# First feed-forward of a macaron block: casts and subtractions of the projections one group later, first statistics two groups ahead

**Profiler page.** How to read it: one execution, slowest core, us unless ns; L and a number is a source line. 1 busy time by engine, 2 the same in 40 slices (tenths; PEclk the granted TensorE clock), 3 DMA queues, 4 the chain that set the end, 5 groups by cost and what they waited for, 6 DMA issues and landing times. The chain is left out here.

```text
span 3044.7 us, 50766 instructions
## 1 busy us (share of the span) xinstructions
PE 2607.9 (86%) x14188; PEld 2101.3 (69%) x14188; DVE 2318.7 (76%) x7838; ACT 1589.6 (52%) x2065; POOL 1465.0 (48%) x972
## 2 busy tenths in 40 slices
PE   4999899899478889788988488888788888799999
PEld 3777777777356777667776367767677766688888
DVE  4677777777278888878888878888788888466666
ACT  2444444544256666556665256666566665244443
POOL 0232232322477777667776367777677775000000
PEclk7999999999789999999999789999899999899999
DMA  3354554544811111321112131111421111121221
GB/s 90 102 152 130 150 150 123 159 135 129 249 28 42 42 42 42 98 96 42 42 42 55 41 121 37 35 42 42 129 75 36 37 42 38 34 63 62 62 62 55
DMA packets 231285, 239.54 MB, mean 79 GB/s; under 512 B 43856, under 2 KB 176976, under 8 KB 230736
## 3 DMA queue, kind: packets, MB, share of 16 engines
q1 hardware_dynamic: 231248, 239.10, 27.5%
HBM read 142.43 MB, written 96.60 MB: 79 GB/s over the span
## 5 line engine op out<-in xcount | busy, mean ns | idle before, releaser
L1515 ACT ACTIVATE relus<-zp 128x1024 f32<-128x1024 f32 x512 | 522.6, 1022 | 351.1 <-PE zp L1420 337.9
L1420 PE MATMUL zp<-ik,iq 128*128 128x512 f32 x2048 | 598.6, 424 | 51.0 <-DMA iq<-iq_scratch 42.4
L1420 PEld LDWEIGHTS zp<-ik,iq 128*128 128x128 f32 x2048 | 377.0, 197 | 177.4 <-ACT relus L1515 68.1
L1431 PE MATMUL pt<-ident,pr 128*128 128x128 f32 x1024 | 186.8, 311 | 172.3 <-ACT pr L1530 142.0
L1405 PE MATMUL op<-v,pTh 128*128 128x256 f32 x1024 | 321.4, 314 | 0.2
L1607 POOL TENSOR_TENSOR u<-u,relus 128x1024 f32<-128x1024 f32 x128 | 305.2, 2385 | 18.9 <-POOL u L1604 0.8
L1604 POOL TENSOR_TENSOR u<-u,relus 128x1024 f32<-128x1024 f32 x128 | 304.8, 2381 | 10.0
L1602 POOL TENSOR_TENSOR u<-u,tie 128x1024 f32<-128x1024 f32 x128 | 307.1, 2399 | 0.0
L1431 PEld LDWEIGHTS pt<-ident,pr 128*128 128x128 f32 x1024 | 127.1, 155 | 256.2 <-ACT pr L1530 169.2
L1406 PE MATMUL op<-v,pTl 128*128 128x256 f32 x1024 | 295.5, 289 | 0.0
L1407 PE MATMUL op<-v,pTh 128*128 128x256 f32 x1024 | 293.8, 287 | 0.0
(11 more groups left out here) (208 smaller groups left out, 7100.2 us busy)
## 6 DMA issues: line engine op xcount, KB each, us to landing
iq<-iq_scratch SPq DMA_DIRECT2D x128, 256.0 KB, 3.9
qT<-qT_scratch SPq DMA_DIRECT2D x64, 256.0 KB, 3.7
kT<-kT_scratch SPq DMA_DIRECT2D x64, 256.0 KB, 4.8
v<-v_scratch SPq DMA_DIRECT2D x32, 512.0 KB, 9.5
xaa<-in_x SPq DMA_DIRECT2D x16, 512.0 KB, 3.6
xra<-in_x SPq DMA_DIRECT2D x16, 512.0 KB, 4.5
csa<-in_cs_t SPq DMA_DIRECT2D x16, 512.0 KB, 3.8
x_scratch<-xoa SPq DMA_DIRECT2D x16, 512.0 KB, 3.2
```

Source lines behind the costliest of these rows:

```text
L1420: ins = pe.matmul(zp[:, n % 2, k * KN:(k + 1) * KN], iq[:, part, head, :], ik[:, keys], start=(part == 0), stop=(part == 1))
L1431: ins = pe.transpose(pt[:, k * P:(k + 1) * P], pr[:, keys], w.ident[:])
L1515: act.activation(relus[:, head, keys], zp[:, n % 2, :], ACT.Relu).then_inc(relu_set, 1)
```

**Starting point.**

| what | value |
| --- | --- |
| median of 3 executions | 3047.7 us (3044.53 to 3049.52) |
| profiled execution | 3046.54 us, span 3044.7 us |
| busy: PE, DVE, ACT, POOL | 2607.9, 2318.7, 1589.6, 1465.0 us |
| first rotation product of a pass, in two passes that follow each other | at 330.90 and 377.86 us: one group takes 46.96 us |
| GpSimd: ql, vl and iql subtractions, mean of one | 2510, 2484 and 2387 ns |
| ScalarE: cast of 128x1024 (qh, vh), mean of one | 1058 and 1051 ns |
| DVE waits for TensorE ahead of the first two rotation products after 374 us | 2.69 and 2.68 us |
| `hh` cast and `hl` subtraction of DVE without a neighbour on GpSimd | 0.42 and 0.69 us |

**Reference program.**

```python
x = x + 0.5 * ffn(layernorm(x))        # F = 1024, gelu, one expert, times its router probability
x = x + attention(layernorm(x))        # rope on Q and K, 4 index heads, the 64 best keys of 2048 for each row
x = x + 0.5 * ffn(layernorm(x))

def ffn(x):
    p = softmax(x @ Wr.T)[:, 7:8]
    return (gelu(x @ W1[7] + b1[7]) @ W2[7] + b2[7]) * p
```

**Modification.** The high casts and low subtractions of queries, keys and values of group `g-2`, and the index queries' subtraction, are all made in pass `g` after the exponential of the router, in one row; before, they were spread over up and down phase of passes `g-1` and `g`. GpSimd makes each subtraction in two halves, and begins after the low part of the transposed input is set. All stores of a group stand together, in pass `g+2`. The statistics for the first normalisation of group `g+2` are made in pass `g` between the last residual and the values, and ScalarE normalises after hidden blocks 1 and 3 in place of 6 and 7.

```diff
--- before.py
+++ after.py
@@ -398,20 +398,22 @@
                     sp.dma_start(d.v[part, :, bass.ds(tile, RT), :], f32(t[:])).then_inc(v_stored, 16)
                 sp.dma_start(d.iw[:, bass.ds(tile, RT), :], vf[:, :, D:D + IH]).then_inc(v_stored, 16)
 
+            def store_projected(g):
+                store_i(g)
+                store_v(g)
+                store_q(g)
+                store_k(g)
+
             def body(g, before=2, more=2):
                 if before > 1:
                     load_cs(g - 1)
-                    store_v(g - 2)
-                    store_k(g - 2)
                 if more > 1:
                     load_xa(g + 2)
-                if before > 0:
-                    store_q(g - 1)
+                if before > 1:
+                    store_projected(g - 2)
                 store_xo(g)
                 if more > 0:
                     load_xr(g + 1)
-                if before > 0:
-                    store_i(g - 1)
 
             load_xa(0)
             load_xr(0)
@@ -424,12 +426,8 @@
             body(NG - 2, more=1)
             body(NG - 1, more=0)
             load_cs(NG - 1)
-            store_v(NG - 2)
-            store_k(NG - 2)
-            store_q(NG - 1)
-            store_i(NG - 1)
-            store_v(NG - 1)
-            store_k(NG - 1)
+            store_projected(NG - 2)
+            store_projected(NG - 1)
             sp.wait_ge(q_stored, NG * 2 * DC * 16)
             sp.wait_ge(k_stored, NG * 2 * DC * 16)
             sp.wait_ge(i_stored, NG * (4 * DC + 2) * 16)
@@ -594,6 +592,11 @@
                 act.activation(ikh[:], hp[0:ID, 0, :], ACT.Identity, bias=w.bikc[:]).then_inc(ikh_set, 1)
                 act.activation(ikf[:], hp[0:ID, 0, :], ACT.Identity, bias=w.bikc[:]).then_inc(i_read, 1)
 
+            def projected_high(g):
+                values_high(g)
+                rotated_high(g, 0)
+                rotated_high(g, 1)
+
             def ffn(g, before=2, last=False):
                 act.activation(table[:], w.epsilon[:, 0:1], ACT.Gelu)
                 act.wait_ge(router_done, g + 1)
@@ -604,17 +607,15 @@
                         act.wait_ge(hl_set, g * FC + f - 1)
                     act.activation(hf[:, f % 2, :], hp[:, f % 2, :], ACT.Gelu,
                                    bias=w.b1c[:, f:f + 1]).then_inc(hf_set, 1)
-                    if f == 0 and before > 1:
-                        values_high(g - 2)
-                    if f == 1 and before > 1:
-                        rotated_high(g - 2, 1)
-                    if f >= FC - 2 and not last:
+                    if f in (1, 3) and not last:
                         act.wait_ge(rstd_set, g + 2)
-                        normalise(xa, shift, rstd, xn, xn_set, range(2 * (f - FC) + 4, 2 * (f - FC) + 6))
+                        normalise(xa, shift, rstd, xn, xn_set, range(f - 1, f + 1))
                 if not last:
                     split_high(g + 1, tp, xT_done, xTh, xTh_set)
                 act.wait_ge(rx_set, g + 1)
                 act.activation(re[:], rx[:], ACT.Exp).then_inc(re_set, 1)
+                if before > 1:
+                    projected_high(g - 2)
 
             def second_normalise(g, half):
                 act.wait_ge(rstd2_set, 2 * g + half + 1)
@@ -624,8 +625,6 @@
                 if before > 0:
                     split_high(g - 1, yT, yT_done, yTh, yTh_set)
                 ffn(g, before, last)
-                if before > 0:
-                    rotated_high(g - 1, 0)
                 second_normalise(g, 0)
                 if before > 0:
                     index_queries(g - 1, 0)
@@ -642,14 +641,11 @@
                 body(g)
             body(NG - 1, last=True)
             split_high(NG - 1, yT, yT_done, yTh, yTh_set)
-            values_high(NG - 2)
-            rotated_high(NG - 2, 1)
-            rotated_high(NG - 1, 0)
+            projected_high(NG - 2)
             for c in range(DC):
                 index_queries(NG - 1, c)
             index_keys(NG - 1)
-            rotated_high(NG - 1, 1)
-            values_high(NG - 1)
+            projected_high(NG - 1)
 
         @block.gpsimd
         def _(pool):
@@ -670,46 +666,53 @@
 
             def rotated_low(g, which):
                 pool.wait_ge(qh_set, 2 * g + which + 1)
-                pool.tensor_tensor(ql[:, which, :, :], rot[:, which, :, :], f32(qh[:, which, :, :]),
-                                   ALU.subtract).then_inc(ql_set, 1)
+                for c in range(DC):
+                    ins = pool.tensor_tensor(ql[:, which, c, :], rot[:, which, c, :], f32(qh[:, which, c, :]),
+                                             ALU.subtract)
+                ins.then_inc(ql_set, 1)
 
             def values_low(g):
                 pool.wait_ge(vh_set, g + 1)
-                pool.tensor_tensor(vl[:], vf[:, :, 0:D], f32(vh[:]), ALU.subtract).then_inc(vl_set, 1)
+                for r in range(0, RT, 2):
+                    ins = pool.tensor_tensor(vl[:, r:r + 2, :], vf[:, r:r + 2, 0:D], f32(vh[:, r:r + 2, :]),
+                                             ALU.subtract)
+                ins.then_inc(vl_set, 1)
 
             def index_low(g):
                 pool.wait_ge(iqh_set, (g + 1) * DC)
                 pool.wait_ge(i_read, g * NI + DC)
                 if later(g):
                     pool.wait_ge(i_stored, g * (4 * DC + 2) * 16)
-                pool.tensor_tensor(iql[:], iqf[:], f32(iqh[:]), ALU.subtract).then_inc(iql_set, 1)
-
-            def body(g, before=2, last=False):
+                for c in range(DC):
+                    ins = pool.tensor_tensor(iql[:, c, :], iqf[:, c, :], f32(iqh[:, c, :]), ALU.subtract)
+                ins.then_inc(iql_set, 1)
+
+            def projected_low(g):
+                index_low(g)
+                values_low(g)
+                rotated_low(g, 0)
+                rotated_low(g, 1)
+
+            def body(g, before=2, more=2):
                 if before > 1:
-                    values_low(g - 2)
-                if not last:
-                    first_std(g + 1)
-                if before > 1:
-                    rotated_low(g - 2, 1)
-                if before > 0:
-                    rotated_low(g - 1, 0)
+                    if more > 0:
+                        pool.wait_ge(xTl_set, (g + 2) * DC)
+                    projected_low(g - 2)
                 second_std(g, 0)
                 second_std(g, 1)
-                if before > 0:
-                    index_low(g - 1)
+                if more > 1:
+                    first_std(g + 2)
 
             first_std(0)
+            first_std(1)
             body(0, before=0)
             body(1, before=1)
-            with pool.Fori(2, NG - 1) as g:
+            with pool.Fori(2, NG - 2) as g:
                 body(g)
-            body(NG - 1, last=True)
-            values_low(NG - 2)
-            rotated_low(NG - 2, 1)
-            rotated_low(NG - 1, 0)
-            index_low(NG - 1)
-            rotated_low(NG - 1, 1)
-            values_low(NG - 1)
+            body(NG - 2, more=1)
+            body(NG - 1, more=0)
+            projected_low(NG - 2)
+            projected_low(NG - 1)
 
         @block.vector
         def _(dve):
@@ -816,18 +819,20 @@
                     dve.wait_ge(i_stored, g * (4 * DC + 2) * 16)
                 dve.tensor_tensor(ikl[:], ikf[:], f32(ikh[:]), ALU.subtract).then_inc(ikl_set, 1)
 
-            def body(g, before=2, last=False):
+            def first_stats(g):
+                dve.wait_ge(xa_loaded, (g + 1) * 16)
+                if later(g):
+                    dve.wait_ge(xn_set, g * RT)
+                row_stats(xa, st, mv, ve, nm, stats, range(RT))
+
+            def body(g, before=2, more=2):
                 if before > 0:
                     split_low(g - 1, yT, yTh, yTh_set, yTl, yTl_set)
                 for f in range(FC):
                     split_hidden(g, f)
-                    if f == 1 and not last:
-                        dve.wait_ge(xa_loaded, (g + 2) * 16)
-                        dve.wait_ge(xn_set, (g + 1) * RT)
-                        row_stats(xa, st, mv, ve, nm, stats, range(RT))
                     if f == 4:
                         router_max(g)
-                if not last:
+                if more > 0:
                     split_low(g + 1, tp, xTh, xTh_set, xTl, xTl_set)
                 n = router_prob(g)
                 if before > 0:
@@ -840,20 +845,25 @@
                     products(g - 1, 3)
                 residual(g, 1, n)
                 if before > 0:
+                    if more > 1:
+                        first_stats(g + 2)
                     values(g - 1)
                     rotated(g - 1, 1)
                     index_keys_low(g - 1)
+                elif more > 1:
+                    first_stats(g + 2)
                 clear_steps()
 
-            dve.wait_ge(xa_loaded, 16)
-            row_stats(xa, st, mv, ve, nm, stats, range(RT))
+            first_stats(0)
```

(6 more changed lines are left out.)

**Effect.** Change in run time: -2.3%.

The changed kernel takes 2976.12 us (median of 4 runs, 2974.99 to 2978.42) against 3047.3 us: the ratio is 0.9768, 95% interval 0.9751 to 0.9785, or 71 us less.

What follows compares the result with a forecast made beforehand. TensorE was taken to set the pace in the first feed-forward; 5.5 us saved per group over about 14 groups gives 77 us, and the end adds 8: 3047.7 - 77 + 8 = 2979 us, range 2958 to 3008.

Steps and rivals of the forecast that it cites:

- The transposes wait for the late normalisation: End of the up phase: normalising two groups ahead, after hidden blocks 1 and 3, takes away about 3.0 us per group.
- The held DVE operations cost TensorE 1.5 us in a pass: Up phase: two DVE operations beside GpSimd subtractions last 2.27 and 2.77 us; TensorE's idle 1.5 us should mostly go.
- The clock gives back 1.0 us: Between 368 and 374 us: clock was 0.79; without an idle gap ahead, about 1.0 us more comes back per group.
- 5.5 us in a pass, 77 us in all: First feed-forward: summed gain of 5.5 us in a group, over about 14 groups 77 us.
- Moving the statistics helps in the up phase: Up phase: with statistics gone and casts and subtractions moved out, TensorE's idle 1.5 us should mostly go.
- The down phase has room for 10 us of GpSimd: Down phase: four moved GpSimd pieces fill about 10 us, ending before the second statistics; nothing counted in steady state.
- 8 us more at the end: After the last group: two more subtractions (5 us) and their stores, counted as 8 us.
- The strongest way to the other side: GpSimd holds DVE's rotation and residual; index projections wait about 6 us more per group: 3063 us; chance of slower 0.04.

**Why the total was right, and how far its split held.**

The main cause of the 71 us is that GpSimd's long subtractions no longer run beside DVE in the up phase of the hidden blocks. With all of the change in place but two spare subtractions of the same size put back there, whose result nobody uses, the kernel took 3018.5 us in place of 2976.1, and a pass of a group 44.4 us in place of 41.2. From the other side: with the casts and subtractions moved alone the pass fell from 46.2 to 42.3 us (2997.4 us in all), with the statistics and the normalisation moved alone only to 44.4 us (3021.0 us). Two of the three high casts of ScalarE put back into the up phase cost 0.4 us in a pass. The new place of the stores was not tried alone; between 130 and 660 us no engine that computes waited for a transfer, before or after.

How it works: GpSimd's subtraction of 128x1024 lasts 2.5 us. A cast or subtraction of a hidden block on DVE that starts beside it (0.43 and 0.69 us by themselves) ends only 0.3 to 0.5 us after GpSimd's instruction has, and lasts 2.3 to 2.8 us. The next gelu needs its buffer, TensorE the bank that gelu frees; so 4 us lost on DVE became 1.7 us of an idle TensorE with the normalisation moved alone, and 2.4 us with the spare subtractions. In the down phase the same subtractions fall beside DVE work on PSUM, which is not held (0.75 us either way), and beside two rotations that are (1.8 us each in place of 0.7), for which DVE has time: it waits 2.7 us for TensorE just before. The Trainium skill, SBUF — State Buffer, section Who interferes with whom, has it that DVE and GpSimd share a pair of ports as an exclusive lock, which a DVE instruction with two SBUF inputs or in a two-port mode needs, and that whoever comes second waits for the whole instruction. The trace agrees: beside the spare subtractions, a cast that began 0.05 us after the first of them took 2.62 us and the subtraction behind it, with two SBUF inputs, 2.75 us. That the cast was in a two-port mode no row shows.

Point by point:

- *The transposes wait for the late normalisation, 3.0 us in a pass.* This is the step that failed as a price of the place. The gap of 4.0 us was measured rightly, but all of it above the transposes' own time was given to where the normalisation stands. With the normalisation put back after blocks 6 and 7, and all else changed, the same gap was 2.24 us, the pass only 1.1 us longer than in the changed kernel and the kernel at 2997.5 us. The rest of the wait was inherited: gelu of block 6 had itself waited 2.46 us for a held subtraction of DVE, and the normalisation stood behind it in ScalarE's order. With GpSimd's work left in the up phase the price is another: moving the statistics and the normalisation alone closed the gap to 0.8 us, and the pass fell by 1.8 us, 0.75 of them the clock; without a new wait of 1.23 us that only this kernel has it would be about 3.0 us, an estimate. So some 2 us of a pass are shared, and either half of the change takes them away (3.9 and about 3.0 us by themselves, 5.0 together). A wait says who came last, not who was late of his own.
- *The held DVE operations cost TensorE 1.5 us in a pass.* Right in kind, too small: two spare subtractions put back there cost 3.2 us (0.4 of them the clock), and moving casts and subtractions alone, with the normalisation still late, took away 3.9 us (0.75 of them the clock). The 1.5 us were the idle time of TensorE within the up phase, without what went on behind it into the transposes; and 0.3 us of them, from 367.74 to 368 us, were already counted in the gap of 4.0 us.
- *The clock gives back 1.0 us.* Nearly: the passes before took 45.4 and 46.9 us in turn, at granted clocks of 1.00 and 0.96, so it was 1.5 us in every second pass, 0.75 in the mean. The 0.79 came from a pass in which it fell. With the casts moved and the normalisation late it stayed at 1.00 from pass to pass, with a wait of 0.6 us still ahead of the last transposes.
- *5.5 us in a pass, 77 us in all.* Measured 5.0 us in each of 13 passes (65.0 us) and 7.5 us up to the third pass, 72.5 us together. Of the 7.5 us, 5.6 lie in one more pass, so about 14 groups gave 70.6 us. The 46.96 us of the prediction was the longer of the two kinds of pass.
- *Moving the statistics helps in the up phase.* It does not by itself: with GpSimd's work moved and the normalisation late, the pass takes 42.3 us with the statistics in the up phase and with the statistics two groups ahead. They are needed early only so that the normalisation can be.
- *The down phase has room for 10 us of GpSimd.* It had, apart from 0.7 us of TensorE ahead of the index queries. Splitting the subtractions into halves did not help: with whole ones the pass was 0.4 us shorter, since DVE is held once (2.50 us) and not twice (1.76 and 1.77 us).
- *8 us more at the end.* This term was wrong, it was 0: from the last router maximum to the first product of attention 78.8 us passed before and 78.7 us after. GpSimd's values and rotations of the last group but one run from 695.1 to 702.6 us, beside TensorE's last query and key projections, and the sync engine has issued their stores by 707.2 us. The two subtractions and stores that the prediction saw do come after the last product, and from the first value product to attention it takes 31.9 us in place of 29.7. But as much is won ahead of it: from the first of the last query and key products to the first value product TensorE needs 15.3 us in place of 17.8.
- *The strongest way to the other side: rotation and residual held in each pass, 6 us.* The rotations were held, for 2.2 us of DVE in a pass; TensorE saw 0.7 us of it.

The predicted 2979 us and the measured 2976 us agree in part by luck: the 77 us for the passes, 4.5 too many, were set off by the 8 us at the end, which did not come. The sum for a pass was near, 5.5 against 5.0 us, because the change removes both causes, and then it does not matter to which of them their shared wait is booked. Had the change been only one of its halves, the same split would have given a wrong time: at least 3.0 us in a pass for the statistics and the normalisation alone, where 1.8 were measured, and 1.5 to 2.5 us for the casts and subtractions alone, where 3.9 were measured.

What stays open: why the clock fell in every second pass and not in each, with equal gaps ahead of it; and the 2.4 us by which everything from attention on is longer after the change. It is the same code, and in the profiles of the six other kernels that stretch took 2226 to 2236 us, so no cause is claimed for it.

**What to carry to other kernels.**

When an engine waits for a late result, follow the chain once more: put the piece that looks late back or forward alone before it is given the whole wait. Work that GpSimd does "for free" is not free beside DVE's casts and its instructions that read two tensors of SBUF; place it where DVE works from PSUM or waits anyhow, and look at DVE's own maximum durations, not only at who waits for GpSimd. If DVE must be held, one long hold can be cheaper, as it was here by 0.4 us in a pass, than two short ones with a DVE instruction between each.

**What the runs showed that was not expected.**

A tiny instruction is held as long as a big one: with the statistics and the normalisation moved alone, the scaling of 128x4 numbers (`vea`) took 1.83 us in place of 0.17 beside GpSimd, and the router's probability of 128x4 (`pra`) took 0.90 us in the changed kernel and 2.00 us in it with whole subtractions, in place of 0.16. The kernel before had such a hold in its down phase: the scaling of 128x2 numbers took 1.24 us at 387.25 us, while the statistics of 128x256 just ahead of it, which also lay beside GpSimd's subtraction, took 0.75 us as they do alone. And the exchange goes both ways: with DVE's rotations between the halves, GpSimd's four pieces took 5.49 us, where 4.92 us sufficed at the end of the stage with DVE quiet.
